# One half of an edge test moved to ScalarE, three small steps moved in time, in a graph attention kernel on eight cores

## The chip, the cores and the metric

The kernel runs on all 8 cores of one Trainium2 chip. The metric is device microseconds of the slowest core; 155.18 us is the median of three runs (155.02 to 155.3).

## The reference

One graph attention layer over 8192 nodes with 128 features, then a residual sum and a layer norm. `adj` is a dense 8192 x 8192 matrix of 0 and 1.

```python
h = x @ W.T + b_W
a1, a2 = a_vec[:D], a_vec[D:]
e = (h @ a1)[:, None] + (h @ a2)[None, :] + b_a[0]
e = where(e > 0, e, 0.2 * e)
scores = where(adj > 0, e, -9e15)
h_prime = softmax(scores, axis=1) @ h
out = layernorm(x + h_prime)
```

## The kernel before

Each core owns 1024 rows of the result and reads its 1024 x 8192 part of `adj`, turned so that the 8192 columns lie on the partitions. The columns come in 64 tiles of 128, two tiles to a pair (32 pairs), four to a quad (16 quads), eight to a group (8 groups). A row's score is `s1[row] + s2[col]`, so its exponential is a product of a row factor and a column factor, one pair of factors for positive sums (slope 1) and one for negative ones (slope 0.2). The kernel multiplies x by the two column factors ahead of time, and the attention sums become matmuls of two 0/1 masks (edge and positive, edge and negative) with these products. The row factors `u` come in only at the end, block by block (8 blocks of 128 rows).

For each pair p the work is:

- SyncE loads 1 MB of adjacency into a ring of 8 slots (L281). The load of pair p waits until both engines have made the edges of pair p - 8.
- ScalarE makes two sign arrays, one for each tile (`signs`, L358).
- The edges, a byte for each entry, are made from the adjacency by VectorE (`edges`, L732). Where `on_scalar(p)` is true, VectorE makes the first half (1024 columns) and ScalarE the second (`shared_edges`, L376). It is true for pairs 1 to 7, for pairs 9 to 21 except those divisible by 4, and then for 25 and 29.
- VectorE makes the positive masks (L737) from edges and signs, and the negative masks (L742).
- TensorE waits for the negative masks of the pair and then runs 16 groups (2 tiles x 8 blocks) of one matmul of 258 columns (L535) and two of 129 (L537), into eight accumulators that stay in PSUM.

Once for each quad, VectorE makes the product of x and the column factors (`product`, L682), ScalarE rounds it to the high parts in f16 (`high_parts`, L371) and VectorE makes the low parts (L717). ScalarE makes the column factors of a group (`column_factors`, L349, L350) from scores that VectorE made (L656), and for each group a sum of squares of x (`sum_of_squares`, L391), which only a range check near the end reads. `SQUARES_AT` says at which pair each of the eight stands. VectorE's `row_factors` (three instructions on 8 elements, L767 to L770) prepare the argument of the exponential `u`, which ScalarE takes behind pair 16 (L418).

The order on each engine is written out by hand. ScalarE, in pair p: signs, its half of the edges, column factors, high parts, sum of squares, and at pair 16 `u`. VectorE, in pair p: positive masks, from pair 8 on the edges of pair p + 1, negative masks, low parts, product, scores, then up to pair 7 the edges of pair p + 1 and, at pair 7, `row_factors`. The edges of pair 8 are therefore made in pair 7's turn, with `row_factors` behind them.

The last six tiles (58 to 63) are done block by block, so that the first block ends early. Ahead of them TensorE waits for a scaled weight that ScalarE makes after its last sum of squares (L421). Behind them come, for each block, the factors, the transposition, the weight, the layer norm and the store.

Of the kernel before, what the change touches and what calls it, by code (L numbers as in the profile page):

```python
# [45 lines left out]
EARLY_PAIRS = 8  # L46
# [18 lines left out]
def gat_rows(nc, adj_t, x_groups, params, out):  # L65
# [5 lines left out]
    PAIRS, PPG = TILES // PAIR, GROUP // PAIR  # L71
# [4 lines left out]
    with ctx:  # L76
# [129 lines left out]
        X_AFTER = {1: 2, 3: 3, 5: 4, 7: 5}  # L206
        X_AFTER.update({(r - 1) * PPG - AHEAD - 1: r for r in range(6, GROUPS + 1)})

        SQUARES_AT = {4: 0, 8: 1, 22: 2, 24: 3, 26: 4, 28: 5, 30: 6, 31: 7}

        PRODUCT_AT = {1: 1, 3: 2, 4: 3, 6: 4, 7: 5}
        PRODUCT_AT.update({2 * q - 4: q for q in range(6, QUADS)})
# [10 lines left out]
        def on_scalar(p):  # L223

            if p < EARLY_PAIRS:
                return p > 0
            if p < LATE_PAIR:
                return p % 4 > 0
            return p % 4 == 1

        def act_edges_before(p):

            return sum(on_scalar(n) for n in range(p))
# [97 lines left out]
        def _(act):  # L331
# [34 lines left out]
            def high_parts(q):  # L366

                act.wait_ge(prod_done, q)
                if 2 * q >= PART_RING:
                    act.wait_ge(pair_done, 2 * q + 2 - PART_RING)  # L370
                nc.scalar.copy(quad_parts(q, 0), prod[:, q % PROD_RING, :, :, :]).then_inc(hi_done, 1)  # L371
# [13 lines left out]
            def sum_of_squares(g):  # L385

                act.wait_ge(first_col, 1)
                act.wait_ge(top_col, g + 1)
                if g >= 1:
                    act.wait_ge(x_sq_done, g)  # L390
                nc.scalar.activation(square[:], x_all[:, g * GROUP:(g + 1) * GROUP, :].rearrange("p t d -> p (t d)"), ACT.Square,  # L391
                                     accum_out=x_sq[:, g:g + 1]).then_inc(x_sq_done, 1)
# [11 lines left out]
            for p in range(PAIRS):  # L404
                if p >= 1:
                    signs(p, 0)
                signs(p, 1)
                if on_scalar(p):
                    shared_edges(p)
                if p in FACTORS_AT:  # L410
                    column_factors(FACTORS_AT[p])
                if p in HIGH_AT:
                    high_parts(HIGH_AT[p])
                if p in SQUARES_AT:
                    sum_of_squares(SQUARES_AT[p])
                if p == 4 * PPG:
                    act.wait_ge(u_arg, 2)
                    nc.scalar.activation(u[:], s1_col[:, 2:4, :], ACT.Exp).then_inc(u_exp, 1)  # L418
# [211 lines left out]
        def _(dve):  # L630
# [16 lines left out]
            def column_scores(tiles):  # L647
                for t in tiles:
                    if t == 0:
                        dve.wait_ge(x_in[t // QUAD], 16)  # L650
                    elif t % GROUP == 0:
                        dve.wait_ge(x_in[t // GROUP + 1], 16)
                    if t >= SCRAPS:

                        dve.wait_ge(s2_done, t - SCRAPS + 1)
                    nc.vector.scalar_tensor_tensor(scrap[:, t % SCRAPS, :], x_all[:, t, 0:D], -1.0, w2_row[:], ALU.mult, ALU.mult,  # L656
                                                   accum_out=s2_neg[:, t:t + 1]).then_inc(s2_done, 1)
# [35 lines left out]
            def product(q):  # L693

                dve.wait_ge(top_col, range_of(q))
                dve.wait_ge(vk_done, range_of(q))
                if q == 2:
                    dve.wait_ge(first_lo, 2)
                elif q > 2:
                    dve.wait_ge(lo_done, q - PROD_RING)  # L700
                x_times_v(prod[:, q % PROD_RING, :, :, :], q * QUAD, (q + 1) * QUAD).then_inc(prod_done, 1)
# [9 lines left out]
            def low_parts(q):  # L711

                dve.wait_ge(prod_done, q)
                if 2 * q >= PART_RING:
                    dve.wait_ge(pair_done, 2 * q + 2 - PART_RING)
                dve.wait_ge(hi_done, q)
                nc.vector.tensor_tensor(quad_parts(q, DA), prod[:, q % PROD_RING, :, :, :], quad_parts(q, 0), ALU.subtract).then_inc(lo_done, 1)  # L717
# [11 lines left out]
            def edges(p):  # L729
                edges_room(dve, p)  # L730
                cols = slice(0, R if on_scalar(p) else PAIR * R)
                nc.vector.tensor_scalar(edge[:, p % SIGN_RING, cols], adj_ring[:, p % ADJ_RING, cols], 0.0, float(EDGE),  # L732
                                        ALU.is_gt, ALU.mult).then_inc(edge_done, 1)

            def positive(p, words):

                return nc.vector.scalar_tensor_tensor(masks[:, p % MASK_RING, 0, words], edge32[:, p % SIGN_RING, words], EDGE * WORD,  # L737
                                                      sign32[:, p % SIGN_RING, words], ALU.bitwise_and, ALU.bitwise_and)

            def negative(p, words):  # L740

                return nc.vector.scalar_tensor_tensor(masks[:, p % MASK_RING, 1, words], edge32[:, p % SIGN_RING, words], EDGE * WORD,  # L742
                                                      masks[:, p % MASK_RING, 0, words], ALU.bitwise_and, ALU.bitwise_xor)

            def rest_of_rows():

                dve.wait_ge(late_in, 16)
                nc.vector.tensor_tensor(x_rows[:], x_all[:, 0:BLOCKS, 0:D],
                                        par_part(B_ROWS).rearrange("p (a d) -> p a d", a=1).to_broadcast([P, BLOCKS, D]),
                                        ALU.add).then_inc(rest_base_done, 1)  # L750
# [14 lines left out]
            def row_factors():  # L765
                dve.wait_ge(s1_col_step, 1)
                nc.vector.scalar_tensor_tensor(s1_col[:, 1, :], s1_col[:, 0, :], SLOPE, s1_col[:, 0, :], ALU.mult, ALU.max).then_inc(s1_col_step, 1)  # L767
                dve.wait_ge(s1_col_step, 2)
                nc.vector.tensor_tensor(s1_col[:, 2, :], s1_col[:, 0, :], s1_col[:, 1, :], ALU.subtract).then_inc(u_arg, 1)
                nc.vector.scalar_tensor_tensor(s1_col[:, 3, :], s1_col[:, 0, :], SLOPE, s1_col[:, 1, :], ALU.mult, ALU.subtract).then_inc(u_arg, 1)  # L770

            def range_flag_parts():

                dve.wait_ge(s2_done, TILES)
                nc.vector.tensor_reduce(range_part[:, 0:1], s2_neg[:], AX.X, ALU.min, negate=True).then_inc(range_step, 1)
                nc.vector.tensor_reduce(range_part[:, 1:2], s2_neg[:], AX.X, ALU.max).then_inc(range_step, 1)
# [6 lines left out]
            def range_over_first():  # L783
                dve.wait_ge(range_step, 1)
                nc.vector.tensor_scalar(ranges[:, 3:4], range_part[:, 0:1], tops[:, 2:3], None, ALU.add).then_inc(range_step, 1)
# [41 lines left out]
            for p in range(PAIRS):  # L827

                whole = slice(0, WORDS)
                if p > 0:  # L830
                    dve.wait_ge(sign_done, p * PAIR + 1)
                    dve.wait_ge(edge_done, p + 1)
                    if on_scalar(p):
                        dve.wait_ge(act_edge_done, act_edges_before(p + 1))
                    if p >= MASK_RING:

                        dve.wait_ge(pair_done, p - MASK_RING + 1)
                    positive(p, whole).then_inc(pos_done, 1)
                    if EARLY_PAIRS <= p < PAIRS - 1:
                        edges(p + 1)  # L840
                    dve.wait_ge(pos_done, p + 1)
                    negative(p, whole).then_inc(neg_done, 1)
                if p in LOW_AT:
                    low_parts(LOW_AT[p])
                if p in PRODUCT_AT:
                    product(PRODUCT_AT[p])
                column_scores(SCORES_AT[p])
                if p < EARLY_PAIRS:
                    edges(p + 1)
                if p == PPG + 3:  # L850
                    row_factors()
                if p == PAIRS - 2:
                    range_flag_parts()
                    range_over_first()
                if p == PAIRS - 1:
                    rest_of_rows()
# [205 lines left out]
```

## Time and profile before

| | |
|---|---|
| median of three runs | 155.18 us |
| the profiled execution | 155.85 us |
| its longest span (core 5) | 154.1 us |
| spans of the eight cores | 152.6 to 154.1 us |
| TensorE busy on core 5 | 136.5 us, 89% |
| VectorE busy on core 5 | 136.8 us, 89% |
| ScalarE busy on core 5 | 129.8 us, 84% |
| bytes moved by DMA | 38.82 MB, mean 252 GB/s |

A span runs from the first to the last instruction of a core. The execution's time is longer than its longest span by what lies around it. Times in the rows below are microseconds from the start of the core's own span. In rows in order of time, the second number is the duration; two instructions that follow each other on VectorE or ScalarE overlap by about 0.1 us, so the step from one start to the next is shorter than the duration. A number in square brackets is the idle time of the engine before the instruction, with what ended it.

### The profile page before, as it was taken

What the parts mean: (1) busy time and instruction counts of PE and PEld (TensorE: products, weight loads), DVE (VectorE), ACT (ScalarE), POOL (GpSimd) and SP (SyncE); (2) the same over time, 40 slices, a digit from 0 to 9 for tenths busy, and PEclk for the clock granted to TensorE, in tenths of its full rate; (3) what the DMA queues carried; (4) which work ended last, traced back from release to release, by engine and by line L of the source; (5) the groups of instructions that cost most, each with busy time, mean ns of one, the idle gap of its engine ahead of it and who ended that gap; (6) DMA issues with size and microseconds to landing.
All of it is one profiled execution on the core that took longest, in us unless ns stands there. A gap on an engine that the chain in (4) does not pass through costs nothing.

```text
span 154.1 us, 4200 instructions; the slowest of 8 cores (152.6 to 154.1 us)
## 1 busy us (share of the span) xinstructions
PE 136.5 (89%) x1621; PEld 122.8 (80%) x1621; DVE 136.8 (89%) x356; ACT 129.8 (84%) x178; POOL 11.2 (7%) x26
## 2 busy tenths in 40 slices
PE   6898896979999599999999999999999998999620
PEld 1696785978888589899999999999999997899410
DVE  4359999999999999999996999999999999777880
ACT  3259998998987999999997999998999999536650
POOL 2000100202020000500400030030000000000000
PEclk9999999999999999999999999999999999999995
DMA  5799999999999999999999999999999400000111
GB/s 90 128 314 347 318 295 348 324 326 311 330 320 338 347 323 314 314 338 345 285 322 349 342 321 330 347 340 334 311 332 346 172 17 0 4 0 17 36 55 47
DMA packets 7512, 38.82 MB, mean 252 GB/s; under 512 B 832, under 2 KB 2112, under 8 KB 3520
## 3 DMA queue, kind: packets, MB, share of 16 engines
q1 hardware_dynamic: 7488, 38.51, 76.8%
q8 instruction: 14, 0.23, 0.7%
q14 instruction: 10, 0.08, 0.2%
HBM read 37.98 MB, written 0.52 MB: 250 GB/s over the span
## 4 chain that ended last, share of the span: by engine, by line
DVE 31%; DMA 18%; PE 8%; issue 7%; ACT 5%; DVEq 1%; ACTq 0%; SPq 0%
DMA adj_ring<-adj_t 18%; DVE edge L732 8%; DVE masks L737 6%; DVE parts L717 5%; DVE prod L682 4%; PE psum L537 3%; DVE masks L742 3%; PE psum L535 3%; ACT sign L358 3%; DVE scrap L656 2%; ACT edge L376 1%; DVE y L882 1%; PE psum L574 1%; DVE stats L887 1%; PE psum L570 0%
## 5 line engine op out<-in xcount | busy, mean ns | idle before, releaser
L535 PE MATMUL psum<-parts,masks 128*128 128x258 f16 x512 | 118.3, 273 | 7.3 <-DVE masks L742 4.2
L537 PE MATMUL psum<-parts,masks 128*128 128x129 f16 x1024 | 118.4, 221 | 0.0
L537 PEld LDWEIGHTS psum<-parts,masks 128*128 128x128 fp8e4 x1024 | 99.8, 97 | 6.7
L358 ACT ACTIVATE sign<-s_row,s_neg 128x1024 int8<-128x1024 f32 x63 | 68.4, 1136 | 0.0
L535 PEld LDWEIGHTS psum<-parts,masks 128*128 128x128 fp8e4 x512 | 50.3, 98 | 10.2 <-DVE masks L742 5.0
L732 DVE TENSOR_SCALAR edge<-adj_ring 128x1024 uint8<-128x1024 int32 (+1 forms) x31 | 27.6, 890 | 1.2 <-DMA adj_ring<-adj_t 1.2
L737 DVE SCALAR_TENSOR_TENSOR masks<-edge,sign 128x512 uint32<-128x512 uint32 (+1 forms) x33 | 22.3, 675 | 1.2 <-ACT edge L376 0.4
L376 ACT ACTIVATE edge<-adj_ring,half 128x1024 int8<-128x1024 int32 x19 | 21.6, 1135 | 0.9 <-DMA adj_ring<-adj_t 0.9
L742 DVE SCALAR_TENSOR_TENSOR masks<-edge,masks 128x512 uint32<-128x512 uint32 (+1 forms) x33 | 22.0, 667 | 0.3
L682 DVE TENSOR_TENSOR prod<-x_all,vk 128x1032 f32<-128x1032 f32 (+1 forms) x17 | 19.7, 1161 | 0.1
L717 DVE TENSOR_TENSOR parts<-prod,parts 128x1032 f16<-128x1032 f32 x15 | 18.4, 1224 | 0.0
L371 ACT CAST parts<-prod 128x1032 f16<-128x1032 f32 x15 | 15.8, 1054 | 1.5 <-DVE prod L682 1.5
L656 DVE SCALAR_TENSOR_TENSOR scrap<-x_all,w_row 128x128 f32<-128x128 f32 x60 | 14.3, 284 | 0.0
L328 POOL TENSOR_SCALAR vk<-v,tops 128x16 f32<-128x16 f32 (+1 forms) x8 | 5.7, 708 | 84.4 <-ACT v L350 84.4
L433 ACT ACTIVATE scaled<-psum,u 128x258 f32<-128x258 f32 x8 | 3.8, 476 | 6.2 <-PE psum L537 6.2
L391 ACT ACTIVATE scaled<-x_all 128x1032 f16<-128x1032 f32 x8 | 8.4, 1053 | 0.0
L487 PE MATMUL psum<-busy 128*128 128x512 f16 x15 | 5.9, 516 | 1.4 <-POOL busy L314 1.4
L574 PE MATMUL psum<-wt,num_t 128*128 128x128 f32 x16 | 3.7, 310 | 2.1 <-ACT num_t L439 2.1
L326 POOL COPY x_all<-tops 128x8 f32<-128x8 f32 (+1 forms) x8 | 4.8, 604 | 7.9 <-DVE tops L669 7.9
L861 DVE SCALAR_TENSOR_TENSOR high<-psum,u,scaled 128x129 f32<-128x129 f32 x8 | 2.8, 353 | 2.7 <-ACT scaled L433 2.7
L656 DVE DVE_READ_ACCUMULATOR scrap<-x_all,w_row 128x1 f32 x60 | 4.8, 80 | 0.0
L574 PEld LDWEIGHTS psum<-wt,num_t 128*128 128x128 f32 x16 | 2.4, 190 | 2.7 <-ACT num_t L439 2.7
(95 smaller groups left out, 72.8 us busy)
## 6 DMA issues: line engine op xcount, KB each, us to landing
adj_ring<-adj_t SPq DMA_DIRECT2D x31, 1024.0 KB, 25.9
x_all<-x_groups SPq DMA_DIRECT2D x7, 516.0 KB, 26.9
adj_ring<-adj_t SPq DMA_DIRECT2D x2, 512.0 KB, 8.9
x_all<-x_groups SPq DMA_DIRECT2D x2, 258.0 KB, 4.8
out<-o SPq DMA_DIRECT2D x8, 64.0 KB, 1.6
par<-params SPq DMA_DIRECT2D x1, 128.0 KB, 24.7
par<-params SPq DMA_DIRECT2D x1, 66.0 KB, 2.9
```

The source lines that it names most:

```text
L358: nc.scalar.activation(sign[:, p % SIGN_RING, k * R:(k + 1) * R], s1_row[:], ACT.Sign, bias=s2_neg[:, t:t + 1], scale=-1.0).then_inc(sign_ ...
L371: nc.scalar.copy(quad_parts(q, 0), prod[:, q % PROD_RING, :, :, :]).then_inc(hi_done, 1)
L376: nc.scalar.activation(edge8[:, p % SIGN_RING, R:PAIR * R], adj_ring[:, p % ADJ_RING, R:PAIR * R], ACT.Sign, bias=half[:], scale=-1.0).the ...
L391: nc.scalar.activation(square[:], x_all[:, g * GROUP:(g + 1) * GROUP, :].rearrange("p t d -> p (t d)"), ACT.Square, accum_out=x_sq[:, g:g ...
L535: nc.tensor.matmul(acc_pos(b), mask(0), part(0, 0, PARTS), start=(t == 0), stop=(t == TILES - 1), skip_group_check=True)
L537: last = nc.tensor.matmul(acc_neg(b), mask(1), part(1, lo, lo + DA), start=False, stop=(t == TILES - 1 and lo > 0), skip_group_check=True)
L656: nc.vector.scalar_tensor_tensor(scrap[:, t % SCRAPS, :], x_all[:, t, 0:D], -1.0, w2_row[:], ALU.mult, ALU.mult, accum_out=s2_neg[:, t:t + ...
L682: return nc.vector.tensor_tensor(out, x_all[:, lo:hi, :].rearrange("p t (a d) -> p t a d", a=1).to_broadcast([P, hi - lo, 2, DA]), vk[:, : ...
L717: nc.vector.tensor_tensor(quad_parts(q, DA), prod[:, q % PROD_RING, :, :, :], quad_parts(q, 0), ALU.subtract).then_inc(lo_done, 1)
L732: nc.vector.tensor_scalar(edge[:, p % SIGN_RING, cols], adj_ring[:, p % ADJ_RING, cols], 0.0, float(EDGE), ALU.is_gt, ALU.mult).then_inc(e ...
L737: return nc.vector.scalar_tensor_tensor(masks[:, p % MASK_RING, 0, words], edge32[:, p % SIGN_RING, words], EDGE * WORD, sign32[:, p % SIG ...
L742: return nc.vector.scalar_tensor_tensor(masks[:, p % MASK_RING, 1, words], edge32[:, p % SIGN_RING, words], EDGE * WORD, masks[:, p % MASK ...
```

## The change

```diff
-        SQUARES_AT = {4: 0, 8: 1, 22: 2, 24: 3, 26: 4, 28: 5, 30: 6, 31: 7}
+        SQUARES_AT = {12: 0, 16: 1, 22: 2, 24: 3, 26: 4, 28: 5, 30: 6, 31: 7}
...
             if p < EARLY_PAIRS:
                 return p > 0
             if p < LATE_PAIR:
-                return p % 4 > 0
+                return p == EARLY_PAIRS or p % 4 > 0
             return p % 4 == 1
...
                 column_scores(SCORES_AT[p])
                 if p < EARLY_PAIRS:
                     edges(p + 1)
-                if p == PPG + 3:
+                if p == 3 * PPG + 2:
                     row_factors()
```

`EARLY_PAIRS` is 8 and `PPG` is 4. So `on_scalar(8)` becomes true: ScalarE makes the second half of pair 8's edges, behind its signs of pair 8, and VectorE only the first. `row_factors` moves from pair 7 to pair 14 on VectorE. On ScalarE the sums of squares of groups 0 and 1 move from pairs 4 and 8 to pairs 12 and 16; at pair 16 the sum stands ahead of `u`. No other instruction is added, and the sums read and write what they did.

## Rows read from the trace of the kernel before

**Rows 1.** The cores: span and mean granted clock.

```profile
core 0: 153.4 us, clock 0.976
...
core 5: 154.1 us, clock 0.987
```

**Rows 2.** Busy time by stage on core 0: stage, its length, each engine's busy us.

```profile
50.00:79.00 29.00, 27.14 (x349) 25.13 (x350) 28.82 (x73) 29.00 (x35) 4.12 (x4) 1.00 1.00 329
79.00:104.00 25.00, 25.00 (x331) 23.58 (x329) 25.00 (x53) 24.65 (x29) 2.21 (x3) 1.00 1.00 338
104.00:130.50 26.50, 26.50 (x350) 24.94 (x348) 26.28 (x36) 26.47 (x33) 0.00 (x0) 1.00 0.63 210
```

**Rows 3.** ScalarE of core 0 in order of time, pairs 5 to 9.

```profile
35.51 0.30 ACT L349 ACTIVATE v<-s_neg,tops 128x8 f32<-128x8 f32 x1 [0.67 <-DVE scrap L656]
...
45.12 2.18 ACT L358 ACTIVATE sign<-s_row,s_neg 128x1024 int8<-128x1024 f32 x2
48.22 1.07 ACT L371 CAST parts<-prod 128x1032 f16<-128x1032 f32 x1 [0.91 <-DVE prod L682]
49.19 1.06 ACT L391 ACTIVATE scaled<-x_all 128x1032 f16<-128x1032 f32 x1
...
50.24 2.18 ACT L358 ACTIVATE sign<-s_row,s_neg 128x1024 int8<-128x1024 f32 x2
52.32 1.14 ACT L376 ACTIVATE edge<-adj_ring,half 128x1024 int8<-128x1024 int32 x1
```

**Rows 4.** VectorE of core 0 in order of time, pairs 7 to 9.

```profile
43.66 0.69 DVE L732 TENSOR_SCALAR edge<-adj_ring 128x1024 uint8<-128x1024 int32 x1
44.43 0.74 DVE L737 SCALAR_TENSOR_TENSOR masks<-edge,sign 128x512 uint32<-128x512 uint32 x1
...
48.10 1.22 DVE L732 TENSOR_SCALAR edge<-adj_ring 128x2048 uint8<-128x2048 int32 x1
49.24 0.16 DVE L767 SCALAR_TENSOR_TENSOR s_col<-s_col 128x8 f32<-128x8 f32 x1
...
49.59 0.68 DVE L737 SCALAR_TENSOR_TENSOR masks<-edge,sign 128x512 uint32<-128x512 uint32 x1
...
53.65 0.69 DVE L737 SCALAR_TENSOR_TENSOR masks<-edge,sign 128x512 uint32<-128x512 uint32 x1 [0.18 <-ACT edge L376]
```

**Rows 5.** TensorE of core 0, first matmul of pair 8.

```profile
51.54 0.28 PE L535 MATMUL psum<-parts,masks 128*128 128x258 f16 x1 [1.75 <-DVE masks L742]
```

**Rows 6.** VectorE of core 0: masks of pairs 19, 29 and 31.

```profile
88.95 0.68 DVE L737 SCALAR_TENSOR_TENSOR masks<-edge,sign 128x512 uint32<-128x512 uint32 x1
...
122.56 0.69 DVE L737 SCALAR_TENSOR_TENSOR masks<-edge,sign 128x512 uint32<-128x512 uint32 x1 [0.18 <-ACT edge L376]
...
129.49 0.69 DVE L742 SCALAR_TENSOR_TENSOR masks<-edge,masks 128x512 uint32<-128x512 uint32 x1
```

**Rows 7.** TensorE of core 0 around the first matmul of pair 31.

```profile
129.72 0.27 PE L535 MATMUL psum<-parts,masks 128*128 128x258 f16 x1
...
129.95 0.27 PE L535 MATMUL psum<-parts,masks 128*128 128x258 f16 x1
...
130.24 0.28 PE L535 MATMUL psum<-parts,masks 128*128 128x258 f16 x1
```

**Rows 8.** ScalarE of core 0: pairs 19 and 24, and the end.

```profile
87.08 1.14 ACT L376 ACTIVATE edge<-adj_ring,half 128x1024 int8<-128x1024 int32 x1
...
103.73 1.07 ACT L371 CAST parts<-prod 128x1032 f16<-128x1032 f32 x1 [0.35 <-DVE prod L682]
...
128.52 0.38 ACT L421 ACTIVATE wt<-par,tops 128x128 f32<-128x128 f32 x1
```

**Rows 9.** ScalarE of core 5: its two idle times behind pair 16.

```profile
84.29 1.15 ACT L376 ACTIVATE edge<-adj_ring,half 128x1024 int8<-128x1024 int32 x1 [0.91 <-DMA adj_ring<-adj_t]
...
105.23 1.06 ACT L371 CAST parts<-prod 128x1032 f16<-128x1032 f32 x1 [0.56 <-DVE prod L682]
```

**Rows 10.** The page's DMA issues: count, KB each, median us to landing.

```profile
adj_ring<-adj_t SPq DMA_DIRECT2D x31, 1024.0 KB, 25.9
```

## The prediction

> **What bounds the kernel now.** I read four views, in this order. The comparison of the cores [rows 1] first, since the metric is the slowest core: the reader is to see that core 5 is 0.7 us longer than core 0. The profiled execution took 155.85 us for a longest span of 154.1, so 1.75 lie outside the span; the median of the runs shown, 155.18, is 0.67 below it and answers to a longest span of 155.18 - 1.75 = 153.43, which is that of core 0. I therefore take core 0 as the core that sets the runs shown, and core 5 as a disturbed one.
>
> Then the busy time by stage on core 0 [rows 2]. From 50 us to 130.5 us three engines are full at once. ScalarE is busy 29.00 of 29.00 us, then 24.65 of 25.00, then 26.47 of 26.50. VectorE is busy 28.82, 25.00 and 26.28. TensorE is busy throughout the last two stages. Some 0.35 us is all that ScalarE has free in 80 us, and that is the number to keep.
>
> Third, the order of time of ScalarE and VectorE around pairs 8 and 9 [rows 3, 4]. ScalarE is not full before 50 us: it sat idle 0.67 us at 35.51 behind the scores, and 0.91 at 48.22, where the high parts of quad 5 waited for their product. VectorE runs without a gap. TensorE pays for VectorE here: 1.75 us before pair 8, for its negative masks [rows 5].
>
> Last, the end of the loop, on VectorE, TensorE and ScalarE [rows 6 to 8]. VectorE's positive masks of pair 29 waited 0.18 us for ScalarE's half of the edges (122.56), and from there it works without a gap to the negative masks of pair 31, which end at 129.49 + 0.69 = 130.18. TensorE's first matmul on pair 31 starts at 130.24; the one before it of its kind began at 129.95, and they follow at 129.95 - 129.72 = 0.23, so TensorE was free at 130.18 and lost only 0.06. So the end is set by ScalarE's edges of pair 29, then 7.6 us of VectorE, then TensorE and the closing. Cores bare of DMA waits differ only in when they began.
>
> **Part 1: half of the edges of pair 8 move to ScalarE.** VectorE's whole-pair instruction has a step of 49.24 - 48.10 = 1.14 us. In its place stands a half as at pair 7: 43.66 to 44.43, 0.77 up to the masks that wait for it. With the row factors gone too (part 2), the positive masks of pair 8 start at 48.10 + 0.77 = 48.87, not 49.59: 0.72 earlier [rows 4]. ScalarE gets one more half, step 1.04 (from the signs at 50.24, two of them 2.08, to the edges at 52.32, and from there to 53.36 by the same step as the signs). It goes in at 45.12 + 2.08 = 47.20 and ends its step at 48.24; the high parts behind it began at 48.22, so it costs 0.02: the idle 0.91 hides it, and if that idle were gone it would cost its 1.04 [rows 3]. The instruction queued behind it, the high parts of quad 5, feeds VectorE a pair later. The data are there: VectorE read the same slot at 48.10 with no wait. The queue of loads on SyncE waits for both halves of pair 8 before the load of pair 16; both are done at about 48.9 instead of 49.3, so that load is not late. The number of ScalarE halves to be awaited rises by one for every later load, with no instruction added.
>
> **Part 2: the row factors move from pair 7 to pair 14.** Three small VectorE instructions, from 49.24 to 49.59, 0.35 us [rows 4]. They come back whole behind pair 14. Their reader, the exponential on ScalarE in pair 16, is then still more than a pair away, so nobody waits.
>
> **Part 3: two sums of squares move.** One takes a step of 50.24 - 49.19 = 1.05 us of ScalarE [rows 3]. The one at pair 4 was free: behind it ScalarE waited 0.67 us for scores at pair 5 (35.51) and 0.91 at pair 8. Taking it out saves nothing, because those waits grow by as much. The one at pair 8 was not free: the signs of pair 9 can start 1.05 - 0.02, about 1.04 us, earlier. Put back at 12 and at 16 both lie in the full stretch. ScalarE's ledger against before: -1.04 from pair 9, +0.01 behind pair 12, +1.06 behind pair 16.
>
> **What becomes of it.** VectorE's gain first grows: at pair 9 its 0.18 wait for ScalarE's edges goes as well, so it is 0.90 ahead, and TensorE's stall shrinks by as much. Behind pair 14 the row factors take 0.35 back: 0.55 ahead. Then ScalarE comes 1.06 late. VectorE's masks cannot start sooner than 0.19 after the end of ScalarE's edges (52.32 + 1.14 to 53.65, rows of pair 9 in [rows 3, 4]). For pair 19 the edges ended at 87.08 + 1.14 = 88.22 and the masks began at 88.95 [rows 6, 8]; now the edges end at 89.28 and the masks begin at 89.47, which is 0.52 later than before however early VectorE was. The head start is dead there.
>
> ScalarE's lateness meets one idle time only: 0.35 before the high parts at 103.73 [rows 8]. It was free at 103.38; now at 104.44. The product it waited for comes 0.52 later, near 104.21, so it does not wait, and is 0.71 late. No gap follows. The edges of pair 29 are 0.71 late, VectorE had waited for them already, and the end moves by 0.71. The other gate of TensorE near the end is the scaled weight, 128.52 + 0.38 = 128.90 [rows 8], now 129.61; four matmul groups at 0.23 follow, to 130.55, before the masks at 130.89 + 0.06, so it does not decide.
>
> Sum for core 0: +2.10 (two sums of squares in the full stretch) - 1.04 (one out of pair 8, less the 0.02) - 0.35 (idle filled) = **+0.71 us**; VectorE's -0.90 + 0.35 is overwritten. Against its own execution: core 0 from 153.4 to 154.1. Against the median: 155.18 + 0.71 = **155.89 us**.
>
> Core 5 is different. ScalarE sat idle there 0.91 us at 84.29 for the adjacency of pair 18 and 0.56 at 105.23 [rows 9]. Of 1.06, the first takes 0.91 and the second the other 0.15: it moves by 0. These transfers have 25.9 us from issue to landing [rows 10], so most of that is queue behind other loads, and an earlier or later issue by 1 us should not move a landing. So a profile like this one would show cores 0 and 5 both near 154.1.
>
> **What the stall could be worth instead.** TensorE's idle 1.75 us before pair 8 [rows 5] is the longest wait of the loop, and the change shortens it. Cured and carried to the end, the head start is the 0.90 less the row factors' 0.35 (rival a). The Trainium skill, page "Perfetto Trace Analysis", section "Optimization Strategies", says that where the matmul engine sits idle for others, the engines that block the critical path are to be made faster. Read for this stall alone, it would have the time at 155.18 - 0.55 = 154.63 us, where the ledger has 155.89.
>
> **Rivals.** (a) *The end gains.* If ScalarE's lateness stays hidden, VectorE's -0.90 + 0.35 = -0.55 reaches the end: 154.6 us. It decides at ScalarE's idle time behind pair 16: with 1.06 us of it the end stands still, with 1.61 it gains the whole. Speaks for it: the 1.75 us stall and a VectorE that is always busy. Against it: 0.35 us free. (b) *No change.* The slowest core of the timed runs is one whose landings set its pace, as core 5: ScalarE's idle takes the 1.06, and the time stays at 155.2, up to 155.4 where only part is taken. For it: core 5 is the slowest in this profile. Against it: the median answers to 153.4. (c) *The idle 0.35 does not absorb,* because VectorE's product slips as far as ScalarE does: +1.06, 156.24. Against it: VectorE has 0.5 us of its own room at pair 19. The nearest bounds of the unseen cost, a ScalarE half in pair 8, are 0 and 1.14; I take 0.02, since its cover is a row at the very place; at worst it joins (c).
>
> **How the numbers follow.** About 0.2% (0.31 us) is what a measurement here can tell from no change. Forecast (+0.5 to +0.9): 0.64. (c): 0.07. (b): 0.19. (a): 0.10. Slower by over 0.2% are the forecast and (c), 0.71; within it (b), 0.19; faster (a), 0.10. The range leaves (a) out and holds the rest: from a tenth below (b), 155.1, to (c), 156.25. The likeliest case alone has 155.6 to 156.15.
>
> **What would show it.** TensorE's stall before pair 8 near 1.0 us, no ScalarE idle at the high parts of quad 5, and signs of pair 9 about 1.0 earlier would show parts 1 and 3. Behind pair 16, ScalarE's edges about 1.06 late against core 0 of before; at pair 19 a VectorE wait for them that was not there; no idle before the high parts of quad 13; the negative masks of pair 31 near 130.9. The forecast is wrong if ScalarE shows idle time of half a microsecond or more between pairs 17 and 31 on the slowest core, or if the slowest core waits for adjacency in the middle.

## The result, and the profile after

The changed kernel is slower: 155.89 us median against 155.18, over 14 runs each; ratio 1.0043, 95% interval 1.0022 to 1.0063, which is 0.34 to 0.98 us. The profiled execution alone says the opposite: 155.01 us against 155.85. So the first view is again that of the cores. Two of the twelve runs of experiment 3 below, of 158.2 and 168.71 us, were in a slower state of the chip and are left out of its time and its ratio.

```profile
core 0: 152.6 us, clock 0.985
...
core 2: 152.9 us, clock 0.979
...
core 5: 153.2 us, clock 0.981
```

The longest span is 153.2 us, where before it was 154.1 [rows 1]. A span holds three things that the change does not touch: when TensorE can start on pair 0 (14.3 to 16.5 us in the two profiles), how long adjacency keeps a core waiting, and the closing, which is all that follows the loop. I therefore measure the **loop**: from TensorE's first matmul of pair 0 to its first of pair 31. Both ends are rows in order of time. On core 0 of before:

```profile
15.87 0.27 PE L535 MATMUL psum<-parts,masks 128*128 128x258 f16 x1 [1.32 <-DVE masks L742]
```

With the 130.24 of [rows 7] that is 114.37 us. Cores 0, 1, 2, 6 and 7 of before all have 114.36 to 114.38; cores 3, 4 and 5, which waited for adjacency behind pair 8, have 115.80, 114.87 and 115.57. After, on core 2, which had no such wait:

```profile
15.64 0.27 PE L535 MATMUL psum<-parts,masks 128*128 128x258 f16 x1 [0.92 <-DVE masks L742]
```

```profile
129.29 0.28 PE L535 MATMUL psum<-parts,masks 128*128 128x258 f16 x1 [0.57 <-ACT wt L421]
...
130.56 0.28 PE L535 MATMUL psum<-parts,masks 128*128 128x258 f16 x1 [0.18 <-DVE masks L742]
```

130.56 - 15.64 = 114.92 us, and cores 1, 3, 5 and 6 have 114.94, 114.93, 114.93 and 114.89. Cores 2 and 5 have no wait for adjacency at all in the loop, cores 3 and 6 have two each ahead of pair 8, and on core 1 VectorE waits 0.51 us for it at 53.53 and yet the loop is not longer. So a core that adjacency does not delay is **0.55 us** slower. The rows also show the two gates at the end: TensorE now waits for the weight (0.57) and again for the masks (0.18).

Core 2 of after began pair 0 0.23 us before core 0 of before did (15.64 against 15.87); to compare, add 0.23 to its times. Such sums are called times by the clock of before. ScalarE around pairs 5 to 9, and behind pair 16 (sum of squares at 16, edges of 19, last signs ahead of the high parts of quad 13, those high parts, weight), to be held against [rows 3, 8]:

```profile
35.28 0.30 ACT L349 ACTIVATE v<-s_neg,tops 128x8 f32<-128x8 f32 x1 [1.72 <-DVE scrap L656]
...
44.89 2.18 ACT L358 ACTIVATE sign<-s_row,s_neg 128x1024 int8<-128x1024 f32 x2
46.97 1.13 ACT L376 ACTIVATE edge<-adj_ring,half 128x1024 int8<-128x1024 int32 x1
48.01 1.05 ACT L371 CAST parts<-prod 128x1032 f16<-128x1032 f32 x1
48.97 2.18 ACT L358 ACTIVATE sign<-s_row,s_neg 128x1024 int8<-128x1024 f32 x2
```

```profile
77.47 1.05 ACT L391 ACTIVATE scaled<-x_all 128x1032 f16<-128x1032 f32 x1
...
87.90 1.14 ACT L376 ACTIVATE edge<-adj_ring,half 128x1024 int8<-128x1024 int32 x1
...
102.02 2.18 ACT L358 ACTIVATE sign<-s_row,s_neg 128x1024 int8<-128x1024 f32 x2
104.10 1.06 ACT L371 CAST parts<-prod 128x1032 f16<-128x1032 f32 x1
...
128.84 0.40 ACT L421 ACTIVATE wt<-par,tops 128x128 f32<-128x128 f32 x1
```

The wait at pair 5 is 1.72 us instead of 0.67: the sum of squares taken out of pair 4 is idle time now. Behind the signs of pair 8 the half of the edges (46.97) and the high parts (48.01) follow with no gap, and the signs of pair 9 start at 49.20 by the clock of before, 1.04 earlier. At pair 19 the edges start at 88.13 against 87.08: 1.05 late. The high parts of quad 13 have no idle time ahead of them.

VectorE, to be held against [rows 4, 6], and TensorE's stall before pair 8 [rows 5]:

```profile
47.87 0.69 DVE L732 TENSOR_SCALAR edge<-adj_ring 128x1024 uint8<-128x1024 int32 x1
48.65 0.69 DVE L737 SCALAR_TENSOR_TENSOR masks<-edge,sign 128x512 uint32<-128x512 uint32 x1
...
52.45 0.69 DVE L737 SCALAR_TENSOR_TENSOR masks<-edge,sign 128x512 uint32<-128x512 uint32 x1
```

```profile
82.04 0.69 DVE L737 SCALAR_TENSOR_TENSOR masks<-edge,sign 128x512 uint32<-128x512 uint32 x1 [0.32 <-ACT edge L376]
...
89.24 0.69 DVE L737 SCALAR_TENSOR_TENSOR masks<-edge,sign 128x512 uint32<-128x512 uint32 x1 [0.36 <-ACT edge L376]
...
122.89 0.69 DVE L737 SCALAR_TENSOR_TENSOR masks<-edge,sign 128x512 uint32<-128x512 uint32 x1 [0.20 <-ACT edge L376]
...
129.81 0.69 DVE L742 SCALAR_TENSOR_TENSOR masks<-edge,masks 128x512 uint32<-128x512 uint32 x1
```

```profile
50.60 0.28 PE L535 MATMUL psum<-parts,masks 128*128 128x258 f16 x1 [1.03 <-DVE masks L742]
```

The masks of pair 8 start at 48.88 (49.59 before), those of pair 9 at 52.68 (53.65). At pairs 17 and 19 stand two waits for ScalarE that were not there, 0.32 and 0.36, and the masks of pair 19 start at 89.47 (88.95): the head start is gone and 0.52 lost. It had begun to go earlier. These are the masks of pairs 13 and 15 on core 2 of after:

```profile
67.16 0.69 DVE L737 SCALAR_TENSOR_TENSOR masks<-edge,sign 128x512 uint32<-128x512 uint32 x1 [0.17 <-ACT edge L376]
...
74.35 0.69 DVE L737 SCALAR_TENSOR_TENSOR masks<-edge,sign 128x512 uint32<-128x512 uint32 x1
```

And the masks of pairs 13, 15 and 17 on core 0 of before:

```profile
68.13 0.69 DVE L737 SCALAR_TENSOR_TENSOR masks<-edge,sign 128x512 uint32<-128x512 uint32 x1
...
74.88 0.70 DVE L737 SCALAR_TENSOR_TENSOR masks<-edge,sign 128x512 uint32<-128x512 uint32 x1
...
82.18 0.68 DVE L737 SCALAR_TENSOR_TENSOR masks<-edge,sign 128x512 uint32<-128x512 uint32 x1
```

VectorE is 0.97 early at pair 9 and 0.74 at pair 13, where it waits for ScalarE: behind the sum of squares of pair 12 ScalarE's edges of pair 13 start at 66.06 by the clock of before, against 66.05, so its own lead is used up. Behind the row factors it is 0.30 early at pair 15, and at pair 17 it is 0.09 late (82.27 against 82.18): the head start is dead there, two pairs before pair 19.

The masks of pair 31 end at 130.73 (130.18). TensorE's stall before pair 8 fell from 1.75 to 1.03 us, and it bought nothing.

By stage, core 2, to be held against [rows 2]; columns as there:

```profile
50.00:79.00 29.00, 28.33 (x364) 26.21 (x365) 28.80 (x75) 29.00 (x36) 4.46 (x4) 1.00 0.99 332
79.00:104.00 25.00, 24.90 (x325) 23.14 (x323) 24.33 (x52) 25.00 (x29) 3.99 (x3) 1.00 1.00 339
104.00:130.50 26.50, 25.82 (x337) 24.01 (x334) 26.27 (x37) 26.48 (x33) 0.07 (x1) 1.00 0.59 195
```

ScalarE is busy 25.00 of 25.00 us in the middle stage, where it had 0.35 us free; VectorE's 24.33 and TensorE's 24.90 there are the waits passed on.

Waits for adjacency show on core 0 of after: its loop is 115.49 us.

```profile
48.41 0.69 DVE L732 TENSOR_SCALAR edge<-adj_ring 128x1024 uint8<-128x1024 int32 x1 [0.34 <-DMA adj_ring<-adj_t]
...
53.01 0.69 DVE L732 TENSOR_SCALAR edge<-adj_ring 128x1024 uint8<-128x1024 int32 x1 [0.71 <-DMA adj_ring<-adj_t]
...
67.76 0.69 DVE L732 TENSOR_SCALAR edge<-adj_ring 128x1024 uint8<-128x1024 int32 x1 [0.20 <-DMA adj_ring<-adj_t]
```

### The profile page after: what moved, and what is told of

It is laid out like the page before. It is cut to its first block, busy times and chain, and to the rows that moved or that the text cites. A ratio compares the mean times of both kernels' runs of the same rounds, so it can differ in the third digit from the quotient of the medians.

```text
span 153.2 us, 4203 instructions; the slowest of 8 cores (151.8 to 153.2 us)
## 1 busy us (share of the span) xinstructions
PE 137.4 (90%) x1621; PEld 123.3 (81%) x1621; DVE 136.4 (89%) x356; ACT 130.4 (85%) x179; POOL 13.0 (8%) x26
## 4 chain that ended last, share of the span: by engine, by line
DVE 28%; ACT 23%; issue 9%; PE 8%; DVEq 1%; ACTq 0%
ACT sign L358 13%; DVE masks L742 5%; DVE parts L717 5%; DVE edge L732 4%; DVE masks L737 4%; DVE prod L682 4%; ACT scaled L391 4%; PE psum L537 3%; ACT edge L376 3%; PE psum L535 3%; DVE scrap L656 3%; ACT parts L371 2%; DVE y L882 1%; PE psum L574 1%; DVE stats L887 1%
## 5 line engine op out<-in xcount | busy, mean ns | idle before, releaser
L732 DVE TENSOR_SCALAR edge<-adj_ring 128x1024 uint8<-128x1024 int32 (+1 forms) x31 | 27.1, 874 | 0.0
L376 ACT ACTIVATE edge<-adj_ring,half 128x1024 int8<-128x1024 int32 x20 | 22.7, 1134 | 0.0
L742 DVE SCALAR_TENSOR_TENSOR masks<-edge,masks 128x512 uint32<-128x512 uint32 (+1 forms) x33 | 22.1, 668 | 0.3
L328 POOL TENSOR_SCALAR vk<-v,tops 128x16 f32<-128x16 f32 (+1 forms) x8 | 8.0, 999 | 83.5 <-ACT v L350 83.5
L656 DVE SCALAR_TENSOR_TENSOR scrap<-x_all,w_row 128x128 f32<-128x128 f32 x60 | 14.3, 284 | 0.0
L349 ACT ACTIVATE v<-s_neg,tops 128x8 f32<-128x8 f32 (+1 forms) x9 | 2.6, 293 | 3.1 <-DVE scrap L656 3.1
L326 POOL COPY x_all<-tops 128x8 f32<-128x8 f32 (+1 forms) x8 | 4.3, 537 | 7.4 <-DVE tops L669 7.4
```

What stands on the lines that cost most here:

```text
L376: nc.scalar.activation(edge8[:, p % SIGN_RING, R:PAIR * R], adj_ring[:, p % ADJ_RING, R:PAIR * R], ACT.Sign, bias=half[:], scale=-1.0).the ...
```

## The experiments

Loops are worked out as above. The clean loop is the value on which the cores that adjacency did not delay agree (experiment 3 had one such core); the others are longer. Each ratio is to the kernel before on the same chip; it is estimated with its interval and need not be the quotient of two medians.

| | edit | clean loop, us | time, us | ratio (95%) |
|---|---|---|---|---|
| before | | 114.37 | 155.18 | |
| after | all three parts | 114.92 | 155.89 | 1.0043 (1.0022 to 1.0063) |
| 1 | edges of pair 8 alone | 114.37 | 156.14 | 1.0006 (0.9977 to 1.0034) |
| 2 | sums of squares alone | 114.92 | 156.09 | 1.0000 (0.9972 to 1.0028) |
| 3 | after, square 0 at pair 4 | 113.98 | 156.25 | 0.9979 (0.9944 to 1.0013) |
| 4 | after, squares 0 and 1 left out | 113.70 | 156.56 | 1.0020 (0.9991 to 1.0049) |
| 8 | after, row factors at pair 7 | 114.92 | 155.76 (one run) | |
| 9 | before, short loads | 114.37 | 155.12 | 0.9997 (0.9975 to 1.0018) |
| 10 | after, short loads | 114.93 | 155.55 | 1.0029 (1.0009 to 1.0049) |
| 11 | experiment 3, short loads | 113.88 | 154.62 | 0.9963 (0.9946 to 0.9980) |
| 12 | experiment 3 again | 113.88 | 154.82 | 0.9975 (0.9958 to 0.9993) |

Experiments 1 to 4 ran on one chip together, where the kernel before had 156.18 us; 9 to 12 together later on the same chip, beside 155.20 for the kernel before. Experiments 5 to 8 ran on another chip, where the kernel before had 156.16.

**Experiment 1, the edges alone.**

```diff
-                return p % 4 > 0
+                return p == EARLY_PAIRS or p % 4 > 0
```

> The kernel before with part 1 alone: ScalarE makes half of pair 8's edges; row factors and sums of squares stay where they were. Measure: on a core with no wait for adjacency, the time from TensorE's first matmul of pair 0 to its first of pair 31, 114.37 us before and 114.92 after. ScalarE's ledger theory: the half is hidden in the idle 0.91 us at pair 8, the masks of pair 8 come 0.54 earlier, those of pair 9 wait for ScalarE as before, VectorE's 0.54 is lost there; 114.4, time ratio 1.000. Rival, the stall of TensorE is what counts: 113.8 to 113.9, ratio 0.997. Rival, the half of the edges is itself what costs: 114.9 to 115.4, ratio 1.004 to 1.007.

TensorE of core 0: pair 0, pair 8, and the first matmul of pair 31.

```profile
16.36 0.27 PE L535 MATMUL psum<-parts,masks 128*128 128x258 f16 x1 [0.56 <-DVE masks L742]
```

```profile
51.51 0.28 PE L535 MATMUL psum<-parts,masks 128*128 128x258 f16 x1 [1.24 <-DVE masks L742]
```

```profile
130.74 0.28 PE L535 MATMUL psum<-parts,masks 128*128 128x258 f16 x1
```

The stall is 1.24 instead of 1.75 us, the half microsecond that VectorE was spared, and the loop is 114.38: nothing of it arrives. Core 2 has 114.37. The half of the edges on ScalarE costs nothing either, as forecast. In the loop both rivals are out. The time, 1.0006, has an interval of 0.9977 to 1.0034, which leaves their 0.997 and 1.004 out, but barely.

**Experiment 2, the sums of squares alone.**

```diff
-        SQUARES_AT = {4: 0, 8: 1, 22: 2, ...
+        SQUARES_AT = {12: 0, 16: 1, 22: 2, ...
```

> The kernel before with part 3 alone: the two sums of squares in pairs 12 and 16. Ledger theory: ScalarE is early by 1.05 us from pair 9, late by 1.05 behind pair 16, less 0.44 where it had been idle at pair 24: loop 114.9 to 115.0, ratio 1.004, nearly all that the whole change costs. Rival, the edges moved to ScalarE cost: 114.4, ratio 1.000.

Core 1, whose pair 0 started at 15.63:

```profile
129.27 0.28 PE L535 MATMUL psum<-parts,masks 128*128 128x258 f16 x1 [0.37 <-ACT wt L421]
...
130.55 0.28 PE L535 MATMUL psum<-parts,masks 128*128 128x258 f16 x1 [0.18 <-DVE masks L742]
```

The loop is 114.92 on cores 1, 3 and 6 and 114.93 on core 4: the whole cost of the change is in this edit. The time did not follow, 1.0000 where 1.004 was expected; the interval reaches to 1.0028, so 0.55 us, a ratio of 1.0035, is not in it. In this set of runs the kernel before itself stood 1.0 us higher than in the runs of the result.

**Experiment 3, one sum of squares back.**

```diff
-        SQUARES_AT = {12: 0, 16: 1, 22: 2, ...
+        SQUARES_AT = {4: 0, 16: 1, 22: 2, ...
```

> The changed kernel with the first sum of squares back at pair 4 (the second stays at 16). Ledger theory: ScalarE has no net load more behind pair 16 than before, VectorE keeps some 0.5 us of its head start, and the idle 0.44 us at pair 24 shrinks: loop 113.9 to 114.0, ratio 0.996 to 0.998, the sign of the change turned. Rival, the lateness comes from what stands at pair 16 or from the edges: 114.9, ratio 1.004.

Core 2 alone was nearly free of waits: 113.98. The others lie between 114.40 and 115.88, with waits for adjacency up to 0.99 us behind pair 8. The sign turned on the clean core; the time does not settle it. Experiment 12 repeats it.

**Experiment 4, both sums left out.** The largest square is taken over groups 2 to 7 alone, and the waits that count the sums are lowered by two.

```diff
-        SQUARES_AT = {12: 0, 16: 1, 22: 2, ...
+        SQUARES_AT = {22: 2, ...
...
```

> The changed kernel with the first two sums of squares left out, so the largest square is taken over groups 2 to 7 alone. Ledger theory: ScalarE is 1.04 us early from pair 9 to the end, VectorE becomes the bound with its net 0.6: loop 113.7 to 113.8, ratio 0.995 to 0.997, and no VectorE wait for ScalarE's edges of pair 29. Rival, landings of adjacency set the end of the slowest core: the ratio stays at 1.000 although clean cores gain.

Cores 2 and 4: 113.70 and 113.73, as forecast. One sign that was forecast is not there. Core 2, ScalarE at the high parts of quad 13 and VectorE at the masks of pair 29:

```profile
103.08 1.07 ACT L371 CAST parts<-prod 128x1032 f16<-128x1032 f32 x1 [0.66 <-DVE prod L682]
```

```profile
121.93 0.69 DVE L737 SCALAR_TENSOR_TENSOR masks<-edge,sign 128x512 uint32<-128x512 uint32 x1 [0.19 <-ACT edge L376]
```

VectorE still waits for ScalarE's edges of pair 29. So VectorE's pace holds up to quad 13, where ScalarE now waits 0.66 for it, and from there to pair 29 ScalarE's work sets the pace again. But core 6:

```profile
49.37 0.69 DVE L732 TENSOR_SCALAR edge<-adj_ring 128x1024 uint8<-128x1024 int32 x1 [0.17 <-DMA adj_ring<-adj_t]
...
54.13 0.69 DVE L732 TENSOR_SCALAR edge<-adj_ring 128x1024 uint8<-128x1024 int32 x1 [0.87 <-DMA adj_ring<-adj_t]
...
68.85 0.69 DVE L732 TENSOR_SCALAR edge<-adj_ring 128x1024 uint8<-128x1024 int32 x1 [0.17 <-DMA adj_ring<-adj_t]
```

Its pair 0 began at 15.51, and with these three waits, two more of VectorE (0.34 and 0.20) and two of ScalarE of 0.87 and 0.88 us behind pair 8 its loop is 115.91:

```profile
130.15 0.28 PE L535 MATMUL psum<-parts,masks 128*128 128x258 f16 x1 [0.55 <-ACT wt L421]
...
131.42 0.28 PE L535 MATMUL psum<-parts,masks 128*128 128x258 f16 x1 [0.17 <-DVE masks L742]
```

The two waits of TensorE are there although ScalarE has 2.1 us less to do, and the ratio is 1.0020. In this set of runs what a clean core won did not reach the slowest one, as the rival said. That landings (arrivals of adjacency) are the reason is argued from these waits and not shown.

**Experiments 5 to 7, short loads.** Behind pair 7 each load brings three quarters of its columns; the last quarter of the edges is that of an earlier pair. The instructions of the engines are the same.

```diff
-                    sp.dma_start(adj_ring[:, p % ADJ_RING, :], adj_t[p])...
+                    cols = slice(0, PAIR * R if p < ADJ_RING else PAIR * R * 3 // 4)
+                    sp.dma_start(adj_ring[:, p % ADJ_RING, cols], adj_t[p, :, cols])...
```

> The kernel before with the loads of pairs 8 to 31 cut to three quarters of their columns (the last quarter of each slot keeps the data of the first eight pairs, so those edges are another pair's). Instructions and waits of all engines are the same, only the landings come early. Theory: behind pair 8 no core waits for adjacency, all eight have a loop of 114.3 to 114.4 us as the undisturbed cores of before, and the slowest core gains what its landings cost: ratio 0.990 to 0.997. Rival, landings are no part of the slowest core's time: 1.000.

> The changed kernel with the same short loads (the same part of the edges is another pair's). Ledger theory: all eight cores have a loop of 114.9 us, 0.55 above the short kernel before, and the times of the two differ by 0.4 to 0.7 us. Rival, the change costs because its reads of adjacency come earlier and meet landings: then nothing is left, and the two have the same time.

> The changed kernel with the first sum of squares back at pair 4 and the same short loads. Ledger theory: loop 113.9 to 114.1 on all eight cores, 0.3 to 0.5 us below the short kernel before and 0.9 below the short changed one. Rival, the gain seen on a clean core does not reach the time of the slowest: no difference from the short kernel before.

The times, 204.4, 205.4 and 204.1 us, say nothing here: with the replaced edges some rows of cores 4 to 6 have no edge at all, and these cores take a second pass over the columns. The loops lie ahead of that pass. Before: 114.31 to 114.39 on seven cores. Changed: 114.89 to 114.94 on six. Square at 4: 113.84 to 113.93 on seven. The others of these 24 cores, 114.19 to 115.68, had waited for the adjacency of pairs 2 to 7, which still comes whole. So the 0.55 is not made by earlier reads that meet the landings behind pair 8.

**Experiment 8, the row factors.**

```diff
-                if p == 3 * PPG + 2:
+                if p == PPG + 3:
                     row_factors()
```

> The changed kernel with the row factors back at pair 7. Ledger theory: the place of the row factors is nothing for the end, since VectorE waits for ScalarE at pair 19 either way: loop 114.9 on cores without waits for adjacency; the masks of pair 8 come 0.54 earlier than before instead of 0.72. Rival, the 0.35 us put into the full stretch is what costs: 114.6.

Core 1, whose pair 0 started at 16.31:

```profile
51.46 0.28 PE L535 MATMUL psum<-parts,masks 128*128 128x258 f16 x1 [1.24 <-DVE masks L742]
```

```profile
131.23 0.28 PE L535 MATMUL psum<-parts,masks 128*128 128x258 f16 x1 [0.18 <-DVE masks L742]
```

114.92 us, and the same within 0.01 on cores 0, 2 and 6: the place of the row factors is worth nothing at the end of the loop. Its stall, 1.24, is that of experiment 1, so the move is worth 0.2 us of stall.

**Experiments 9 to 11, short loads without the second pass.** The same short loads, and the bound of the test for a row without an edge raised from 1e20 to 1e31, so that no row answers to it.

> The kernel before with the loads of pairs 8 to 31 cut to three quarters of their columns (the rest of those edges is another pair's), and with the bound of the test for a row without any edge raised so that no row answers to it and the second pass of three cores is not taken. Theory: a loop of 114.4 us on nearly all cores; the slowest core gains what landings behind pair 8 cost it, ratio 0.990 to 0.998. Rival, landings are no part of the slowest core's time: 1.000.

> The changed kernel with the same short loads and the same raised bound. Ledger theory: loop 114.9 us on nearly all cores, and its time is 0.4 to 0.7 us above that of the short kernel before. Rival, the change costs because its earlier reads of adjacency meet landings: the two have the same time.

> The changed kernel with the first sum of squares back at pair 4, the same short loads and the same raised bound. Ledger theory: loop 113.9 us, time 0.3 to 0.6 us below the short kernel before and 0.8 to 1.2 below the short changed one. Rival, the gain of a clean core does not reach the slowest core's time: equal to the short kernel before.

All eight cores of experiment 9 have 114.36 to 114.39. Yet its time, 155.12, is that of the kernel before with whole loads beside it (155.20): no cost of the landings behind pair 8 shows there. The expected 0.990 to 0.998 was missed; the interval, 0.9975 to 1.0018, leaves them 0.4 us at most. Experiment 10: 114.89 to 115.04 on all cores, and 0.43 us above experiment 9. Experiment 11: 113.86 to 114.09, and 0.50 below. Here the loop's +0.55 and -0.49 show in the time: beside the kernel before, both intervals exclude 1. The size of the 0.43 is less sure than its sign, since the intervals of experiments 9 and 10 overlap (up to 1.0018, from 1.0009).

**Experiment 12, the better version again,** whole loads.

> The changed kernel with the first sum of squares back at pair 4, whole loads, once more, for its time on the chip of the short kernels. If landings eat part of the gain, it stands less than 0.45 us below the kernel before, ratio 0.997 to 1.000; if they do not, 0.997 or less.

Core 1, pair 0 at 15.88: ScalarE at the high parts of quad 13, and TensorE at pair 31.

```profile
101.23 2.17 ACT L358 ACTIVATE sign<-s_row,s_neg 128x1024 int8<-128x1024 f32 x2
103.31 1.05 ACT L371 CAST parts<-prod 128x1032 f16<-128x1032 f32 x1
```

```profile
129.76 0.28 PE L535 MATMUL psum<-parts,masks 128*128 128x258 f16 x1 [0.18 <-DVE masks L742]
```

113.88 us. ScalarE goes to the high parts with no idle time; by the clock of before they start at 103.30, 0.43 earlier. Cores 0 to 5 have loops of 113.87 to 113.90. It is the faster kernel: 154.82 us, 0.9975 (0.9958 to 0.9993) of before, where the changed kernel, in its own set of runs, is 1.0043 of before.

## Why the prediction was right, and where it was not

- **What bounds the kernel**, right. ScalarE's full stretch decides; experiments 1 and 2 split the change and put all of the cost in the loop on the sums of squares.
- **Part 1**, right: the masks of pair 8 at 48.88 (forecast 48.87), the half hidden, nothing gained at the end (experiment 1).
- **Part 2**, right at the end: no effect (experiment 8). Its size was off on the way. The prediction has 0.35 us given and taken; at pair 8 it was worth 0.21 of stall (1.24 against 1.03), and between pairs 13 and 15 VectorE's lead fell by 0.44.
- **Part 3**, right: -1.04 at the signs of pair 9, +1.05 at the edges of pair 19 (forecast 1.06). That the sum at pair 4 was free is shown by the wait that grew from 0.67 to 1.72, and by experiment 12.
- **The head start and where it dies**, wrong on the way, right in the outcome. The masks of pair 19 came at 89.47, as forecast, because there they follow ScalarE's edges. But the prediction has VectorE 0.55 ahead until then and puts no wait before pair 19. VectorE had already waited at pair 13, where ScalarE's lead had been used up by the sum at pair 12, and at pair 17, where it was 0.09 late.
- **The idle time that ScalarE fills**, mis-sized. The sum took 0.35 us, the number in the bracket. The bracket counts from the end of the signs:

```profile
101.21 2.17 ACT L358 ACTIVATE sign<-s_row,s_neg 128x1024 int8<-128x1024 f32 x2
```

101.21 + 2.17 = 103.38, then 0.35. But an instruction that need not wait starts at the step of 2.08, in the shadow of the one before it, as the rows of after show: 102.02 to 104.10. The slot lost was 0.44. With 1.04 to 1.05 of lateness, 0.60 stayed (high parts at 104.33 by the clock of before, against 103.73), and 0.55 at pair 31, where the forecast had 0.71. The last 0.05 went on ScalarE too, in steps of 0.02 that no bracket shows. These are the high parts of quad 15 and the sum behind them, on core 0 of before and on core 2 of after:

```profile
117.13 1.07 ACT L371 CAST parts<-prod 128x1032 f16<-128x1032 f32 x1
118.10 1.05 ACT L391 ACTIVATE scaled<-x_all 128x1032 f16<-128x1032 f32 x1
```

```profile
117.47 1.06 ACT L371 CAST parts<-prod 128x1032 f16<-128x1032 f32 x1
118.42 1.06 ACT L391 ACTIVATE scaled<-x_all 128x1032 f16<-128x1032 f32 x1
```

ScalarE is 0.57 late at the first and 0.55 at the second. The 117.13 of before lies 0.04 behind the end of VectorE's product (115.87 + 1.22 = 117.09), as the 103.73 does (102.47 + 1.22 = 103.69): there too ScalarE of before had to wait a little.
- **The sum**, +0.71 for a clean core, was +0.55. That the median of the runs moved by just 0.71 is no proof of the sum: its interval, 0.34 to 0.98, holds both, and with short loads the difference was 0.43. That agreement is luck.
- **Core 5 and rival (b)**, in part. That cores held up by adjacency take up ScalarE's lateness fits the runs of experiments 2 and 4, where neither the loss nor the gain of a clean core showed in the time. In experiments 9 to 12 and in the runs of the result they did show. That the runs of before are set by a clean core fits experiment 9, where all cores are clean and the time is the same; what raised all times by 1.0 us in experiments 1 to 4, on the same chip as 9 to 12, stays open.
- **The spans of the profiled execution**, wrong: 154.1 was foreseen for cores 0 and 5, and the longest was 153.2. Part of it is the clean cores: core 5 of after has a loop of 114.93 from 16.05, core 7 of before 114.36 from 16.09, and yet the spans are 153.2 and 153.4. What differs lies behind the loop.
- **Rival (a)** is out as long as the squares stand at 12 and 16. The head start that it counted on is real: with one of them back at pair 4, the loop is 0.49 us shorter than before, against the 0.55 of the rival.
- **Rival (c)**, that the idle time absorbs nothing, is out: it would have put the clean loop at 115.43.

## What to carry to other kernels

Before an operation is moved, make a ledger for each engine from the move to the end: what it gains in idle time that was there, and what it puts where there is none. Count the idle time in steps from start to start, since the idle time that a profile shows is about 0.1 us short of it. A sum of squares (1.05 us) in front of a wait of 0.67 us was free, and in the full stretch it cost its whole step less the idle time behind it. The longest stall of TensorE, cut by 0.5 us alone (experiment 1) and by 0.7 in the whole change, was worth nothing, because VectorE lost its lead to later waits for ScalarE.

A single execution is the wrong measure for half a microsecond on eight cores. Two rows of one core, the first matmul of the loop and the first of its last pair, repeated to about 0.03 us between clean cores of one execution of the kernel before and to 0.1 between clean cores of different executions of one kernel, and told apart 0.5 us where spans differed by 1.

## What the runs showed of the hardware

The closing is less steady than the loop. From TensorE's first matmul of pair 31 to the end of the span, clean cores needed 22.1 us (core 3 of experiment 11, 128.27 to 150.4) to 23.7 (core 6 of experiment 10, 131.55 to 155.2) with the same instructions.

With whole loads, a core that starts pair 0 early tends to wait more. In the eight executions with whole loads, the 13 cores that started at 14.3 to 14.6 us had loops 0.84 us above the clean one on average (core 4 of experiment 8, from 14.33, had 116.43), and the other 51 had 0.44. It is a tendency only: core 3 of after, from 14.31, was clean, and the longest loop of all, 117.25 us, is that of core 7 of experiment 1, from 15.59. That adjacency does not come earlier for an early core, so that part of what landings cost is a head start given back, is argued and not shown; core 4 of experiment 9, with short loads, started at 14.54 and had 114.37.
